# Half of the next head's scores issued ahead of the value products, in a masked attention and expert kernel

**Trace summary.** One profiled execution on the slowest core, in us unless ns is written; L12 is line 12 of the kernel. 1 busy time (PEld: TensorE's weight loads), 2 busy tenths in 40 slices (PEclk: granted clock), 3 DMA queues, 4 the chain that ended last, 5 costly groups with the idle time before them and its releaser, 6 DMA issues.

```text
span 822.5 us, 24521 instructions
## 1 busy us (share of the span) xinstructions
PE 782.8 (95%) x8886; PEld 694.2 (84%) x8886; DVE 670.8 (82%) x1481; ACT 660.0 (80%) x1051; POOL 303.5 (37%) x674
## 2 busy tenths in 40 slices
PE   5789999999999999999999999995899999999995
PEld 4668888888888888888888888874899999999995
DVE  6888888888888888888888888875788778787881
ACT  5679999899899998998998999994466677777772
POOL 6311034254252452442533524324304424343433
PEclk9899999999999999999999999998799999999999
DMA  9931202022020120220211202007634657576732
GB/s 290 284 75 28 40 10 59 9 53 47 15 60 28 34 61 15 47 60 3 61 36 26 60 22 40 28 6 247 209 125 133 147 157 233 151 236 171 222 78 33
DMA packets 54645, 74.76 MB, mean 91 GB/s; under 512 B 4732, under 2 KB 47356, under 8 KB 54524
## 3 DMA queue, kind: packets, MB, share of 16 engines
q1 hardware_dynamic: 45372, 56.34, 21.4%
q0 software_dynamic: 9152, 16.85, 12.2%
HBM read 65.68 MB, written 16.37 MB: 100 GB/s over the span
## 4 chain that ended last, share of the span: by engine, by line
PE 90%; DVE 3%; DMA 2%; issue 2%; POOL 2%; ACT 1%; DVEq 0%; POOLq 0%; SPq 0%; ACTq 0%
PE ps L923 28%; PE ps L942 15%; PE ps L906 14%; PE ps L1646 13%; PE ps L1661 12%; PE ps L888 2%; PE ps L998 2%; PE ps L1672 1%; PE ps L1635 1%; DMA slots_x<-y_row,slot_of 1%; PE ps L967 1%; PE ps L987 1%; DVE scores L702 0%; DMA scores<-in_L_gnn_x 0%; ACT scores L474 0%
## 5 line engine op out<-in xcount | busy, mean ns | idle before, releaser
L923 PE MATMUL ps<-ident,scores 128*128 128x128 f32 x2048 | 275.9, 278 | 4.2 <-ACT scores L474 2.1
L923 PEld LDWEIGHTS ps<-ident,scores 128*128 128x128 f32 x2048 | 227.8, 141 | 52.8 <-ACT probsT L503 16.7
L474 ACT ACTIVATE scores<-scores,row_min 128x2048 f32<-128x2048 f32 x127 | 256.1, 2017 | 1.6 <-DVE row_min L702 1.6
L503 ACT COPY probsT<-ps 128x512 f32<-128x512 f32 x384 | 212.5, 588 | 53.0 <-PE ps L923 53.0
L702 DVE CUSTOM_DVE_ANT_0 scores<-ps,mask,row_min 128x1024 f32<-128x1024 f32 x128 | 164.4, 1284 | 35.3 <-DVE row_min L692 21.2
L692 DVE CUSTOM_DVE_ANT_0 scores<-ps,mask 128x1024 f32<-128x1024 f32 x128 | 156.6, 1223 | 27.7 <-PE ps L906 23.8
L906 PE MATMUL ps<-keysT,queriesT 96*128 96x512 f32 x512 | 152.5, 419 | 3.6 <-DVE row_min L702 1.7
L942 PE MATMUL ps<-probsT,values 128*32 128x128 f32 x4096 | 138.0, 276 | 0.2
L942 PEld LDWEIGHTS ps<-probsT,values 128*32 128x32 f32 x4096 | 104.3, 109 | 21.2 <-issue 21.2
L1364 POOL DMA_INDIRECT out<-y_sb,ids x43 | 76.4, 1776 | 120.2 <-ACT y_sb L1426 108.4
L906 PEld LDWEIGHTS ps<-keysT,queriesT 96*128 96x128 f32 x512 | 87.2, 191 | 16.6 <-DVE row_min L702 3.1
(11 more groups left out here) (236 smaller groups left out, 1074.3 us busy)
## 6 DMA issues: line engine op xcount, KB each, us to landing
w_raw<-in_L_ffn_W SPq DMA_DIRECT2D x32, 1024.0 KB, 7.1
mask<-in_adj POOLq DMA_DIRECT2D x16, 512.0 KB, 6.0
slots_x<-probsT SPq DMA_DIRECT2D x16, 260.0 KB, 6.9
x_in_sb<-slots_x SPq DMA_DIRECT2D x16, 260.0 KB, 2.7
scores<-in_L_gnn_x SPq DMA_DIRECT2D x4, 512.0 KB, 7.6
x_q<-in_x SPq DMA_DIRECT2D x16, 128.0 KB, 2.5
probsT<-in_x SPq DMA_DIRECT2D x1, 2048.0 KB, 14.5
values<-in_L_gnn_v SPq DMA_DIRECT2D x1, 2048.0 KB, 18.5
```

Of the source, the lines that this page charges most:

```text
L474: nc.scalar.activation(buf, buf, ACT.Exp, bias=row_min[:, 1, g % 4:g % 4 + 1], scale=-1.0, accum_out=row_sum[:, bass.ds(t * H + g, 1)]).th ...
L503: nc.scalar.copy(probsT[:, g, BPG * grp:BPG * grp + BPG, :], t_ps[grp % 2][:, :].rearrange("p (c n) -> p c n", n=P)).then_inc(act_ev, 1)
L923: last = nc.tensor.transpose(t_ps[grp % 2][:, i * P:i * P + P], scores[:, h % SM, m:m + P], ident[:, :])
```

**Starting point.**

| what | value |
|---|---|
| median of three | 821.97 us |
| profiled execution, its time / its span | 824.22 us / 822.5 us |
| PE, DVE, ACT, POOL busy (share of span) | 95%, 82%, 80%, 37% |
| granted TensorE clock, mean | 0.981 |
| 180 to 450 us: busy of 270 us, PE / ACT / DVE | 270.0 / 245.8 / 235.0 us |
| chain that ended last, share on PE | 90% |
| PE idle before its scores (L906), before its transposes (L923), whole run | 3.6 us, 4.2 us |
| PE weight loads idle before the value products (L942), whole run | 21.2 us |

**Task.**

```
x:(2048, 256), adj:(2048, 2048), 8 heads of 32, 16 experts, hidden size 1024, top 2
q, k, v = heads of layernorm(x) * 32**-0.5, x2, v
scores  = where(adj > 0, q @ k.T, -9e15)            # 2048 x 2048 for each head
x       = x + softmax(scores) @ v
w, idx  = top_k(layernorm(x) @ Wg + bg, 2); w = softmax(w)
x       = x + sum over the two experts e: w[e] * (gelu(layernorm(x) @ W1[e] + b1[e]) @ W2[e] + b2[e])
```

**Patch.**

1. Where a head has both value products and scores of a next head, the first half of those scores is issued ahead of the value products, and the second half stays where both were.
2. In the first tile, the three Newton steps of the inverse roots of tiles 1 to 15 go from DVE to GpSimd (POOL), in `other_roots`, and the load of `x_q` for tile 1 goes ahead of the writes of the pad rows.
3. After the last tile, `last_slots` is cut in two, and for tile 14 the DVE copy `copy_out(1)` goes between the two parts.

```diff
     # sync
+        sp.wait_ge(xn_done, 1)
+        sp.dma_start(x_q[:, :], x_t[1]).then_inc(xq_in, 16)
         pad_regions()
...
     # gpsimd
+        def other_roots():
+            at = slice(1, NT)
+            var, root, new = veps[:, at], rstd[:, at], newton[:, at]
+            pool.wait_ge(seeded, 1)
+            for turn in range(3):
+                nc.gpsimd.tensor_tensor(new, root, root, ALU.mult).then_inc(root_step, 1)
+                pool.wait_ge(root_step, 4 * turn + 1)
+                nc.gpsimd.tensor_tensor(new, new, var, ALU.mult).then_inc(root_step, 1)
+                pool.wait_ge(root_step, 4 * turn + 2)
+                nc.gpsimd.tensor_scalar(new, new, -0.5, 1.5, ALU.mult, ALU.add).then_inc(root_step, 1)
+                pool.wait_ge(root_step, 4 * turn + 3)
+                nc.gpsimd.tensor_tensor(root, root, new, ALU.mult).then_inc(root_step, 1)
+                pool.wait_ge(root_step, 4 * turn + 4)
+            nc.gpsimd.tensor_scalar(nscale[:, at], root, -SCALE, None, ALU.mult).then_inc(ln_ready, 1)
...
                 pool.dma_start(masks[1 - odd][:, :], adj_t[it + 1]).then_inc(adj_in, 16)
+                if phase == FIRST:
+                    other_roots()
                 split_queries(it + 1)
...
     # vector
-                if phase == FIRST and h in (2, 3):
-                    for step in ((1,), (2, 3))[h - 2]:
-                        inverse_root(slice(1, NT), step)
+                    dve.sem_inc(seeded, 1)
...
         last_slots(NT - 2)
         copy_out(1)
+        last_slot_numbers(NT - 2)
...
     # tensor
+                if ahead and products:
+                    score(*nxt, 0)
                 if products:
                     value_products(t, half, (h - 6) % 4)
                 if prev is not None:
...
                 if ahead:
-                    score(*nxt, 0)
+                    if not products:
+                        score(*nxt, 0)
                     score(*nxt, 1)
```

More of the change, by code:

```diff
@@ L137, in attention_stage @@
     root_done = sem("root_done")
+    seeded, root_step = sem("seeded"), sem("root_step")
     FAST = NT - 2
@@ L231, in tile @@
         def tile(phase, it, odd):
-            if phase in (FIRST, MID):
+            if phase == MID:
                 wait(sp, xn_done, it + 1)
@@ L810, in last_slots @@
         def last_slots(r):
-            i = r - FAST
-            rows = last_rows[i]
             dve.wait_ge(ediff_ready, r + 1)
@@ L821, in last_slots, with last_slot_numbers @@
             nc.vector.tensor_tensor(ahead[:, :], ahead[:, :], a_ps[:, DC * P + E:DC * P + 2 * E], ALU.add).then_inc(last_step, 1)
+        def last_slot_numbers(r):
+            i = r - FAST
+            rows = last_rows[i]
             dve.wait_ge(ids_ready, r + 1)
@@ L869, in vector @@
         last_slots(NT - 1)
+        last_slot_numbers(NT - 1)
         experts.split_up_low(dve, 0)
```

**Predicted.** PE was taken to set the pace in the middle tiles, with ACT and DVE close behind. 822 + 1 (new order) - 2 (Newton steps) - 1 (last copy) = 820 us, range 812 to 831 us.

**Effect.** Change in run time: +8.4%.

The changed kernel takes 890.93 us (median of 4, 890.57 to 891.58) against 821.93 us before: 69.0 us more, ratio 1.084, 95% interval 1.0826 to 1.0854. The profiled execution has a span of 889.1 us.

The account below looks back on a forecast made before the run.

Parts of the forecast that it names:

- What the order may cost is one more seam: PE, middle tiles: splitting the score halves costs 0 to 0.03 us for each of some 120 heads, likeliest 1 us in all.
- what the earlier half brings to DVE: Middle tiles: DVE gets its first pass sooner, but the next exponential follows ACT's copies, behind transposes 0 and 1, which stay.
- how near the copy of group 2 comes to the transposes that need its bank: Middle tiles: DVE's copy of group 2 comes 0.5 us nearer to the transpose needing its bank; no separate cost given.
- PE's few waits: PE idles 3.6 us before scores and 4.2 us before transposes in the whole run, mostly in the first and last tile.
- the worst way: Value products' first load waits for a score matmul: 0.1 us in 120 heads, 12 us, giving 831 us; slower had chance 0.33.
- the side edits: First tile and after the last, stretches not PE-bound: about 2 us and about 1 us were expected to be saved.
- the value products' gap: PE weight loads: 0.17 us gap before value products stays; waiting for a score matmul adds up to 0.1 us a head.
- the Newton steps moved from DVE to POOL with the earlier load: First tile: twelve Newton steps and the scaling leave DVE, 2.7 us in all, about 2 us of it reaching the end.
- the earlier copy after the last tile: After the last tile: DVE spends 3.23 us at slot numbers; copying ahead of them sends last rows about 1 us sooner.

**Why the prediction was wrong.**

**The main cause: a ring between PE and DVE.** The first score half of head h+1 may only overwrite its PSUM tile when DVE's first mask pass of head h is done. On DVE that pass stands behind the copy of transpose group 2 (the third of four groups of transposed probabilities, and the one that DVE takes out of PSUM), and that copy waits for transposes which PE now issues behind the moved half and the value products. So each half waits for the half before it, through both engines: 4.45 us around in one head of the changed kernel, against 3.84 us for PE's own work in a like head before. With everything else of the change kept and only the half put back behind the transposes, the kernel took 818.72 us, so the moved half costs 72.2 us of 890.93. Work of 0.31 us a head put into the DVE part of the ring (behind the copy, ahead of the first pass) made the changed kernel 34.5 us slower (925.46 us), 0.29 us a head; the same work just outside it (ahead of the copy) left it at 889.7 us against 890.93 us, no difference beyond the intervals. With the half one place later on PE, behind the value products, 53.5 of those 72.2 us were gone (837.4 us). The six heads from 254.87 us on in the changed kernel take 0.97, 1.34, 1.19, 1.24, 1.62 and 1.26 us from first transposes to half, 1.27 us on the mean; 0.82 us is what it takes where no pass is waited for. That is 0.45 us in 121 heads, 54 us, about the same amount.

**The step that failed: "What the order may cost is one more seam".** The forecast asked what the earlier half brings to DVE and expected nothing of it; no run shows a gain from it either. It asked of the order only what the seam between the halves and their neighbours costs, and how near the copy of group 2 comes to the transposes that need its bank. It never put the moved half's own condition to its new place: it is asked for 0.8 us behind the transposes, while DVE is still in that head's first pass. The kernel before shows this distance:

```profile
255.83 1.22 DVE L692 CUSTOM_DVE_ANT_0 scores<-ps,mask 128x1024 f32<-128x1024 f32 x1
256.98 0.08 DVE L692 DVE_READ_ACCUMULATOR2_ANT row_min<- 128x1 f32 x1
```

The first pass of this head began at 255.83 us, and the half that needs its end began at 258.57 us, 2.7 us later. In the new order it would have been asked for 0.82 us behind the transposes of 255.74 us, at about 256.6 us, some 0.5 us ahead of the pass's end (257.06 us).

**Near-empty waits were read as room.** The forecast took from PE's few waits (3.6 and 4.2 us in the run) that an earlier half takes no wait off PE, and did not ask whether it adds one. PE was busy for all of 180 to 450 us of the kernel before and hardly waited, which says that PE sets the pace. It does not say how much later each of its inputs could come, or how much earlier PE could ask for them. Busy shares do not say it either: DVE was busy 87% of that stretch, and yet three more DVE operations a head cost the changed kernel nothing ahead of the copy, and 34.5 us behind it.

**The price of splitting the halves was under-sized.** The seam of two halves apart was taken as 0 to 0.03 us a head, 1 us in all as likeliest, and 0.1 us a head, 831 us, as the worst way. With the first half behind the value products, so that the halves are apart but no first pass is waited for, the time is 837.4 us, 18.7 us over the old order with the side edits. Its trace divides this by distances: the halves apart cost 0.12 us a head, and in the 44 of 113 heads without other small work on PE, transposes 0 of the next head start 0.20 us late, 0.15 us behind the end of the copy of group 2 that empties their PSUM bank. Less 0.05 us a head that the transposes behind the value products gained, that makes an estimate of 18 us. That the copy comes nearer to these transposes was in the forecast, without a price of its own. The forecast's reading of the value products' gap was wrong in detail: it expected the old gap to stay and at most 0.1 us on top. In the changed kernel the gap in the weight loads ahead of the value products is 0.37 us, 0.20 us more than the 0.17 us before, and from the half to the value products it is 0.63 us for about 0.5 us of matmuls.

**The side edits were sized right in sum.** They are the Newton steps moved from DVE to POOL with the earlier load, forecast at 2 us, and the earlier copy after the last tile, forecast at 1 us. With them alone 2.9 us were measured (821.66 to 818.72 us). In the traces the first value products start 1.9 us sooner and the stretch up to the last copy is 1.7 us shorter, so the first was sized right, the second was under-sized, and not all of the 3.6 us reached the end.

**Queues in order, and busy shares.** The first pass of the next head could have broken the ring only by going ahead of the copy on DVE. The Trainium skill, TensorE: Matmul & The Clock Gate, in the section on the array's architectural detail, says that the queues of ScalarE and VectorE are strict first in, first out, and that on TensorE only weight loads are pulled ahead. For VectorE this trace agrees: in the changed kernel DVE ends 0.88 us of idling before the copy at 262.84 us, though the scores for its next first pass had been written by the matmuls of 260.43 us (0.70 us long). A first pass that was ready waited behind a copy that was not. The Trainium skill, Perfetto Trace Analysis, in the section on the most-contended engine, says that TensorE's matmul busy share is not a good measure of how near a kernel is to its roofline, and names the weight loads' busy share as one of two better ones. The trace fits that: in the 300 us from 200 us on matmul busy fell only from 300.0 to 280.9 us, and weight loads from 254.2 to 215.4 us, nearer to the 13% fewer matmuls (3,486 for 3,999).

**What stays open.** Whether the moved half could pay if the last 18.7 us were cured: their division between halves apart and the bank is read from one trace, and no run took one of them away alone. With the changed order kept and the copy of group 2 put behind the next first pass, the wait for the first pass was gone, but another came, 53.3 us at the first transposes of a head, for 901.73 us in all.

**What to carry to other kernels.**

- When an instruction is moved ahead in an engine's order, list what it waits for, and follow each of these through the other engine's program order back to the engine you started on. If the way back goes through something that the move has put behind it, the two form a ring, and its length is the new period.
- Slack is the distance from a wait's release to its use, not the idle time shown. Here PE showed no idle time and the pass was done 1.5 us (257.06 to 258.57 us) before the half that needed it; the move asked for it 2.0 us sooner.
- To find out whether a stretch is on the ring, put the same small work on both sides of the suspected wait: only inside the ring does it cost its length.

**What the hardware showed that was not expected.**

- Three DVE operations of 128x8 in a row take 0.31 us together, though one of them has a record of 0.17 us (the median of 360): the records overlap, with about 0.07 us from one start to the next. None of the three waits for another; that this is why they follow so closely was not tested. In the Newton steps on DVE in the kernel before (46.55 us on, 0.17 us each), each of which waits for the one before it, the starts are 0.21 us apart.
- Two score matmuls and the change to value products take 0.63 us, and four with transposes behind them 1.01 us: the weight loads ahead of the value products idle 0.37 us behind a 512-column matmul and 0.17 us behind a 128-column transpose.
